# Cutting GpSimd's wide steps, moving one stack of the low-rank part and halving the first weight chunk in a two-layer fp32 kernel

## What was changed

- GpSimd: the step that multiplies out `phase` over 1024 columns, and the one for `mag`, are done in two halves of 512; the 1536-column offset step in three of 512; the three rounding steps over 2112 columns in six rounds of three steps over 352 columns.
- ScalarE: `stack_low(1)` stands ahead of the evictions of group 0 instead of behind them.
- VectorE: `split_x_lo(2, 0)` stands between the four masked copies of `select_low(1)` and its subtraction L766; `split_x_lo(2, 1)` stays behind it.
- The identity products of the fold are issued ahead of the low-rank ones, which have to wait for a load.
- The first weight chunk is added, rounded and waited for in two halves of 256 columns; the semaphore counts of `w_sum` and `w_hi_done` go up by one behind it.

```diff
@@ -210,6 +210,10 @@
             return CH + 2 * g
 
 
+        def w_parts(c):
+            return ((1, slice(0, HALF)), (2, slice(HALF, L))) if c == 0 else ((c + 2, slice(0, L)),)
+
+
         def heads_between(g):
             at = sum(sum(BETWEEN[i]) for i in BETWEEN if i < g)
             a, b, c = BETWEEN.get(g, (0, 0, 0))
@@ -342,17 +346,28 @@
                 tt(o.rearrange("p (h n) -> p h n", n=n), v.unsqueeze(2).to_broadcast([P, H, n]),
                    ramp.unsqueeze(1).to_broadcast([P, H, n]), ALU.mult)
 
+            def outer_halves(o, v, ramp, n):
+                for i in range(2):
+                    hs = slice(i * H // 2, (i + 1) * H // 2)
+                    tt(o.rearrange("p (h n) -> p h n", n=n)[:, hs, :], v[:, hs].unsqueeze(2).to_broadcast([P, H // 2, n]),
+                       ramp.unsqueeze(1).to_broadcast([P, H // 2, n]), ALU.mult)
+
             q_at, u_at, v_at, s_at = 0, NQ, NQ + NP, NQ + 2 * NP
-            outer(phase[:, q_at:u_at], turns[:], ramp_b[:], LB)
+            outer_halves(phase[:, q_at:u_at], turns[:], ramp_b[:], LB)
             outer(phase[:, u_at:v_at], turns[:], ramp_a[:], LA)
             ts(phase[:, v_at:s_at], phase[:, u_at:v_at], shift[:, 1:2], 1.0, ALU.add, ALU.mult)
-            ts(phase[:, q_at:v_at], phase[:, q_at:v_at], shift[:, 0:1], 1.0, ALU.add, ALU.mult)
+            for z in (slice(q_at, NQ // 2), slice(NQ // 2, u_at), slice(u_at, v_at)):
+                ts(phase[:, z], phase[:, z], shift[:, 0:1], 1.0, ALU.add, ALU.mult)
             ts(phase[:, s_at:s_at + H], turns[:], 0.5, 0.0, ALU.mult, ALU.add)
             ts(phase[:, s_at + H:], turns[:], 1.0, 0.0, ALU.mult, ALU.add)
-            ts(whole[:], phase[:], 1.0, ROUND, ALU.mult, ALU.add)
-            ts(whole[:], whole[:], 1.0, -ROUND, ALU.mult, ALU.add)
-            tt(phase[:], phase[:], whole[:], ALU.subtract)
-            outer(mag[:, 0:NQ], re_dta[:], ramp_b[:], LB)
+
+            WIDE = (s_at + 2 * H) // 6
+            for i in range(6):
+                z = slice(WIDE * i, WIDE * i + WIDE)
+                ts(whole[:, z], phase[:, z], 1.0, ROUND, ALU.mult, ALU.add)
+                ts(whole[:, z], whole[:, z], 1.0, -ROUND, ALU.mult, ALU.add)
+                tt(phase[:, z], phase[:, z], whole[:, z], ALU.subtract)
+            outer_halves(mag[:, 0:NQ], re_dta[:], ramp_b[:], LB)
             outer(mag[:, NQ:NQ + NP], re_dta[:], ramp_a[:], LA)
             g.nop().then_inc(k_args, 1)
 
@@ -431,8 +446,9 @@
             def split_chunk_hi(c):
                 act.wait_ge(x0_load[c], 16)
                 s.copy(x_hi[:, 0:GH, cols(c)], x_all[:, 0:GH, cols(c)]).then_inc(x_hi_done, 1)
-                act.wait_ge(w_sum, c + 1)
-                s.copy(w_hi[:, c, :], w_raw[:, c, :]).then_inc(w_hi_done, 1)
+                for n, o in w_parts(c):
+                    act.wait_ge(w_sum, n)
+                    s.copy(w_hi[:, c, o], w_raw[:, c, o]).then_inc(w_hi_done, 1)
 
             for c in range(CH):
                 load_w(c)
@@ -493,10 +509,12 @@
                 elif 1 < g < GROUPS - 1:
                     split_x_hi(g + 1, 0)
                     split_x_hi(g + 1, 1)
-                stack_low(g)
+                if g != 1:
+                    stack_low(g)
                 if g == 0:
                     split_x_hi(2, 0)
                     split_x_hi(2, 1)
+                    stack_low(1)
                 if g == ACT_KGEN:
                     act.wait_ge(k_args, 1)
                     s.activation(half_a[:], half_a[:], ACT.Tanh).then_inc(k_funcs, 1)
@@ -535,13 +553,13 @@
 
 
 
+            pe.wait_ge(consts, 2)
+            for c in range(CH):
+                mm(fold_ps[c][:, cols(c)], ident[:], ident2[:], start=True, stop=False, skip_group_check=True)
             pe.wait_ge(ab_load, 16)
             for c in range(CH):
                 r = slice(RANK * c, RANK * c + RANK)
-                mm(fold_ps[c], ab_raw[r, 0:P], ab_raw[r, P:P + L], start=True, stop=False, skip_group_check=True)
-            pe.wait_ge(consts, 2)
-            for c in range(CH):
-                mm(fold_ps[c][:, cols(c)], ident[:], ident2[:], start=False, stop=True,
+                mm(fold_ps[c], ab_raw[r, 0:P], ab_raw[r, P:P + L], start=False, stop=True,
                    skip_group_check=True).then_inc(folded, 1)
 
             def moving(t, g, c):
@@ -571,8 +589,9 @@
 
             def chunk(c):
                 pe.wait_ge(x_hi_done, c + 1)
-                pe.wait_ge(w_hi_done, c + 1)
                 for d in range(CH):
+                    if c > 0 or d % 2 == 0:
+                        pe.wait_ge(w_hi_done, c + 2 if c > 0 else d // 2 + 1)
                     mm(by_head(y_ps[:, d, :]), w_hi[:, c, cols(d)], moving(x_hi, 0, c), start=(c == 0), stop=False,
                        skip_group_check=True)
                 pe.wait_ge(x_lo_done, c + 1)
@@ -647,7 +666,7 @@
             pe.wait_ge(a_lo_done, 1)
             pe.wait_ge(x_hi_done, CH)
             pe.wait_ge(x_lo_done, CH)
-            pe.wait_ge(w_sum, CH)
+            pe.wait_ge(w_sum, CH + 1)
             for c in range(CH):
                 last = low(0, c)
             last.then_inc(low_done, 1)
@@ -711,12 +730,13 @@
 
                 dve.wait_ge(folded, c + 1)
                 dve.wait_ge(w_load[c], 16)
-                v.scalar_tensor_tensor(w_raw[:, c, :], fold_ps[c], LORA_SCALING, w_raw[:, c, :], ALU.mult, ALU.add)\
-                    .then_inc(w_sum, 1)
+                for _, o in w_parts(c):
+                    v.scalar_tensor_tensor(w_raw[:, c, o], fold_ps[c][:, o], LORA_SCALING, w_raw[:, c, o],
+                                           ALU.mult, ALU.add).then_inc(w_sum, 1)
                 dve.wait_ge(x_hi_done, c + 1)
                 v.tensor_tensor(x_lo[:, 0:GH, cols(c)], x_all[:, 0:GH, cols(c)],
                                 f32(x_hi[:, 0:GH, cols(c)]), ALU.subtract).then_inc(x_lo_done, 1)
-                dve.wait_ge(w_hi_done, c + 1)
+                dve.wait_ge(w_hi_done, c + 2)
                 v.tensor_tensor(w_lo[:, c, :], w_raw[:, c, :], f32(w_hi[:, c, :]), ALU.subtract)\
                     .then_inc(w_lo_done, 1)
 
@@ -762,6 +782,8 @@
                         low_sel[:], lab_mask[rows, :].unsqueeze(1).to_broadcast([RANK, GH, P]),
                         low_ps[rows, g % 2, :].rearrange("p (h b) -> p h b", b=P)).then_inc(low_read, 1)
                     dve.wait_ge(low_read, (NLAB - 1) * g + q + 1)
+                if g == 1:
+                    split_x_lo(2, 0)
                 dve.wait_ge(lowst_hi, g + 1)
                 v.tensor_tensor(low_stack[mid, g % 2, :], low_sel[:].rearrange("r h b -> r (h b)"),
                                 f32(low_stack[0:RANK, g % 2, :]), ALU.subtract).then_inc(lowst_lo, 1)
@@ -785,7 +807,9 @@
                     split_x_lo(1, 0)
                     split_x_lo(1, 1)
                 select_low(g)
-                if 0 < g < GROUPS - 1:
+                if g == 1:
+                    split_x_lo(2, 1)
+                elif 1 < g < GROUPS - 1:
                     split_x_lo(g + 1, 0)
                     split_x_lo(g + 1, 1)
                 if g == MASK_GROUP:
```

## The program it belongs to

```python
# layer 0: a dense layer and a low-rank part chosen by each batch row's label
low   = einsum('bsi,bir->bsr', x, lora_A[label])           # rank 32, 5 labels
x     = x + einsum('bsi,oi->bso', x, W) + 0.5 * einsum('bsr,or->bso', low, lora_B_w)
# layer 1: each head convolved with its own kernel K of length 512
dtA   = A * exp(log_dt)                                    # A complex, 64 states a head
K     = 2 * Re(sum_n Ct[h, n] * exp(dtA[h, n] * l))
y     = causal_conv(x, K) + x * D                          # over l, 512 long
x     = x + where(l < length[b], y, 0)
```

## Baseline

| | us |
|---|---|
| median of 3 executions | 204.57 (203.69 to 205.06) |
| the profiled execution, device time | 203.41 |
| its span, first to last instruction | 201.5 |
| around the span | 1.91 |
| TensorE (PE) busy | 190.2, 94% of the span |
| mean granted clock of TensorE | 0.981 |

### One profiled run, no edit

One profiled execution on the slowest core, in us unless ns is written; L12 is line 12 of the kernel. 1 busy time (PEld: TensorE's weight loads), 2 busy tenths in 40 slices (PEclk: granted clock), 3 DMA queues, 4 the chain that ended last, 5 costly groups with the idle time before them and its releaser, 6 DMA issues.

```text
span 201.5 us, 2654 instructions
## 1 busy us (share of the span) xinstructions
PE 190.2 (94%) x937; PEld 158.6 (79%) x937; DVE 117.8 (58%) x145; ACT 89.6 (44%) x142; POOL 95.5 (47%) x128
## 2 busy tenths in 40 slices
PE   7799999439999999999999999999999999999994
PEld 2388887327888888888877888888999999999994
DVE  0699854964705605605800831568989967677653
ACT  2554236610414973433316231286566656556500
POOL 6058889992000037197000000077959966766700
PEclk9999999958999999999999999999999999999999
DMA  6999970000000000000000330014888888887624
GB/s 208 339 364 428 423 293 0 0 0 0 0 3 0 2 0 2 3 0 0 0 0 7 91 127 0 0 44 135 225 291 288 301 269 297 265 274 237 246 108 156
DMA packets 14654, 27.33 MB, mean 136 GB/s; under 512 B 2450, under 2 KB 4914, under 8 KB 13746
## 3 DMA queue, kind: packets, MB, share of 16 engines
q1 hardware_dynamic: 13922, 25.79, 36.9%
q10 hardware_dynamic: 720, 1.38, 2.0%
HBM read 18.69 MB, written 8.47 MB: 135 GB/s over the span
## 4 chain that ended last, share of the span: by engine, by line
PE 92%; ACT 3%; DVE 2%; issue 2%; ACTq 0%
PE y_ps L561 12%; PE y_ps L562 12%; PE y_ps L563 12%; PE k_ps L625 10%; PE k_ps L627 10%; PE k_ps L626 10%; PE low_ps L555 4%; PE low_ps L556 4%; PE low_ps L557 4%; PE y_ps L568 3%; PE y_ps L576 2%; PE y_ps L584 2%; PE y_ps L580 2%; PE low_ps L534 2%; ACT x_all L467 1%
## 5 line engine op out<-in xcount | busy, mean ns | idle before, releaser
L420 POOL TENSOR_TENSOR t_lo<-w_raw,t_hi 128x512 fp32r<-128x512 f32 x32 | 45.7, 1440 | 51.1 <-ACT t_hi L481 51.0
L761 DVE COPY_PREDICATED low_sel<-lab_mask,low_ps 32x512 f32<-32x512 int32 x32 | 23.4, 731 | 46.9 <-PE low_ps L557 45.9
L625 PE MATMUL k_ps<-xs_hi,t_hi 128*128 128x128 f32 (+3 forms) x130 | 41.6, 320 | 0.2 <-DVE x_all L780 0.2
L627 PE MATMUL k_ps<-xs_lo,t_hi 128*128 128x128 f32 (+3 forms) x130 | 41.7, 321 | 0.0
L626 PE MATMUL k_ps<-xs_hi,t_lo 128*128 128x128 f32 (+3 forms) x130 | 41.5, 319 | 0.0
L561 PE MATMUL y_ps<-x_hi,w_hi 128*128 128x512 f32 x104 | 40.6, 391 | 0.0
L563 PE MATMUL y_ps<-x_lo,w_hi 128*128 128x512 f32 x104 | 40.6, 391 | 0.0
L562 PE MATMUL y_ps<-x_hi,w_lo 128*128 128x512 f32 x104 | 40.6, 390 | 0.0
L771 DVE TENSOR_TENSOR xs_lo<-x_all,xs_hi 128x512 fp32r<-128x512 f32 x32 | 30.3, 953 | 4.9 <-ACT xs_hi L475 4.9
L780 DVE COPY_PREDICATED x_all<-len_mask,k_ps 128x512 f32<-128x512 int32 x31 | 23.2, 748 | 11.8 <-PE k_ps L627 11.5
L467 ACT COPY x_all<-y_ps 128x512 f32<-128x512 f32 x30 | 16.6, 591 | 28.5 <-PE y_ps L568 28.5
(11 more groups left out here) (128 smaller groups left out, 219.5 us busy)
## 6 DMA issues: line engine op xcount, KB each, us to landing
w_raw<-k_pad SPq DMA_DIRECT2D x32, 256.0 KB, 4.2
out<-x_all SPq DMA_DIRECT2D x31, 256.0 KB, 3.6
x_all<-in_xt SPq DMA_DIRECT2D x7, 1024.0 KB, 12.8
w_raw<-in_wt ACTq DMA_DIRECT2D x4, 256.0 KB, 5.4
x_all<-in_xt SPq DMA_DIRECT2D x4, 256.0 KB, 7.1
ab_raw<-in_ab SPq DMA_DIRECT2D x1, 320.0 KB, 3.6
a_raw<-in_a_lab ACTq DMA_DIRECT2D x1, 320.0 KB, 7.5
out<-x_all SPq DMA_DIRECT2D x2, 128.0 KB, 1.7
```

What stands on the lines that cost most here:

```text
L420: g.tensor_tensor(t_lo[:, k % TR, :], t_raw[:, k % RAW, ::-1], f32(t_hi[:, k % TR, :]), ALU.subtract).then_inc(t_lo_done, 1)
L625: mm(o, t_hi[:, u, cols(lag)], xs_hi[:, b, x], start=(lag == 0), stop=False, skip_group_check=True)
L627: return mm(o, t_hi[:, u, cols(lag)], xs_lo[:, b, x], start=False, stop=ends, skip_group_check=True)
L761: v.copy_predicated(low_sel[:], lab_mask[rows, :].unsqueeze(1).to_broadcast([RANK, GH, P]), low_ps[rows, g % 2, :].rearrange("p (h b) -> p ...
```

## Measured

Faster: a run takes 4.5% less time than it did.

| | before | after |
|---|---|---|
| median, us | 204.58 (203.69 to 205.06, 4 executions) | 195.40 (194.63 to 195.57, 4 executions) |
| profiled execution, us | 203.41 | 194.63 |
| its span, us | 201.5 | 192.8 |
| TensorE busy in the span | 190.2, 94% | 187.6, 97% |

The ratio is 0.9549, interval 0.9507 to 0.959: 9.2 us, 4.5%. The forecast was 195.9 in 194.5 to 198.8.

The account below looks back on a forecast made before the run. TensorE, busy 190.2 of 201.5 us, was taken as the bound, so only its idle or low-clock time could go. 203.41 - 7.83 - 0.3 + 0.1 = 195.4, taken as 195.9 for the median; range 194.5 to 198.8, own range 194.6 to 197.2.

Parts of the forecast that it names:

- The hole: TensorE ahead of and in `low_group(2)`, waiting for VectorE's second L750: costs 7.83 us, 6.10 waiting and 1.73 half speed.
- Part 1: The new order on ScalarE and VectorE: group 2's input comes 3.4 us early, so the whole 7.83 us go.
- a guard: GpSimd's pieces limit the wait of L766 in group 2, which with uncut steps could be 4.5 us.
- Each VectorE step waits for one GpSimd step: Two-input VectorE steps wait for the running GpSimd step, then get in ahead of the next; seen three times of three.
- a round: Rival: each two-input VectorE step waits for three GpSimd steps (2.3 us), giving 198.6 us; chance 0.12.
- starving: Rival: GpSimd's next piece always gets in first, VectorE's L766 waits until 50.5, giving 213 us; chance 0.02.
- L766 of group 2: VectorE's subtraction at about 43.9 may wait for one GpSimd piece: 0 to 0.4 us of TensorE's time, 0.1 taken.
- GpSimd's cost: Pieces lengthen GpSimd's run, rounding by 5.3 us; `k_args` comes at 51 to 57, nothing on the path.
- The start: Earlier `low(0)` from the first weight chunk's halves and the fold's new order: 0.3 us, bounds 0 and 0.5.
- the fold's order: Identity products ahead of the low-rank ones at the start: -0.1 to +0.15 us, taken as 0.
- The sum, 195.4: Whole kernel, an execution like the profiled one: 203.41 - 7.83 - 0.3 + 0.1 = 195.4 us.
- the step to 195.9: From profiled execution to median: 196.5 with all of the 1.16 us distance kept, 195.4 with none; 195.9 taken.

Follow-up runs that it names:

- e1: Kernel before with only ScalarE's and VectorE's order changed (stack of group 1 earlier, one L750 ahead of L766): 196.25 us against 203.82.
- e2: Kernel before with only GpSimd's steps cut into pieces, order and start kept: 196.14 us against 203.82.
- e7: Kernel before with only ScalarE's order changed, `stack_low(1)` ahead of group 0's evictions, `split_x_lo(2, 0)` not moved: 196.41 us against 204.60.
- e8: Kernel before with one added wait: GpSimd starts its 2112-column steps only after both L750s of group 2: 196.15 us against 204.60.
- e9: Changed kernel with the old order, pieces and new start kept: 195.57 us against 203.88 for the kernel before.
- e4: Changed kernel with GpSimd's steps whole again, new order and start kept: 196.30 us against 203.82 for the kernel before.
- e5: Kernel before with only the first weight chunk in halves, old fold order kept: 203.35 us against 204.60.
- e6: Kernel before with only the fold's identity products issued ahead of the low-rank ones: 203.93 us against 204.60.
- e3: Kernel before with only the start changed, identity products first and first weight chunk in halves: 203.30 us against 203.82.
- e11: Changed kernel run again unaltered, as base of the third series: 195.68 us against 203.88 for the kernel before.
- e10: Changed kernel with the old start, pieces and new order kept: 195.61 us against 203.88 for the kernel before.

## Review

### Why the prediction was right, point by point

- **The hole, 7.83 us.** Right in size and cause. From the last two products of group 1 to `base_of(2, 0)` it is 11.00 us in the profile of before (37.02 to 48.02) and 3.20 in that of after (36.22 to 39.42): 7.80 less. Kernels that touch nothing else (e1, e2, e7, e8) gain 7.6, 7.7, 8.2 and 8.5 us against their own before, and e8 shows that the meeting with GpSimd's wide steps is the cause.
- **Part 1 alone was given "the whole 7.83 us"**, and the prediction took the pieces for a guard. Measured, the order gets it alone, but so do the pieces (e2), and on top of the pieces the order has no measurable value (e9). The prediction didn't ask what the pieces would do without the order; by its own rows (holds of under 1 us each, second L750 near 37.5) it could have said so.
- **Each VectorE step waits for one GpSimd step.** Right in every profile: in each hold exactly one GpSimd step ended, the longest hold of L766 or L750 beside pieces was 0.8 us, and the two rivals with longer holds (a round, starving) are out.
- **L766 of group 2, 0 to 0.4 us.** In the changed kernel it was held 0.44 us and TensorE did not wait. With whole steps the prediction said up to 4.5 us; e4 had 1.67, and 0.91 us on TensorE: at 43.5 the last of the 2112-column steps was just over, and only the `mag` step held it.
- **GpSimd's cost.** `k_args` at 53.75, in the 51 to 57 forecast; the pieces were a little cheaper than estimated, 0.49 and 0.94 instead of 0.56 and 0.96. ScalarE's Tanh at 58.55 against 59.1. Nothing of it on the path.
- **The start, 0.3 us.** The term that was off in the profile (0.72). 0.60 of it is that the first add began at 5.94 instead of 6.54, and that is not the edit's doing: the add began at 5.63 in e5 with the old order of the fold and at 6.64 in e6 with the new one. The halves are left with 0.12, and with 0.31 in e3, inside the prediction's bounds of 0 and 0.5. The four low-rank products took 1.22 and 0.93 us for their two passes in the profile of before and 0.78 and 0.59 in that of after, but 1.22 and 0.86 in e11, the same program. The landing of the loads adds its own scatter. On the median the start is 0.5 to 1.3 in e3, e5 and e6 and -0.1 in e10 against e11; 0.3 is not refuted and not shown. That the fold's order is worth about nothing was right by e6, whose first product was at 8.13 against 8.03.
- **The sum, 195.4, and the step to 195.9.** Profiled execution against profiled execution, the time fell by 8.78 us, where the terms gave 7.63. The hole gave 7.80, 0.80 came ahead of it (forecast 0.3), L766 of group 2 cost nothing instead of 0.1, and 0.18 came behind the hole, which no term has. The profiled execution of after lies 0.8 below its median, so some of the distance of 1.16 stayed, as was allowed for. The median came out inside the own range of 194.6 to 197.2. That it equals the sum for the profiled execution is luck, since the like-for-like time was 194.63; and run again (e11), the change lay 8.20 us under its own before and not 9.18.

### What to carry to other kernels

When TensorE waits for a VectorE subtraction of two SBUF tensors that lasts several times its usual length, look at what GpSimd runs at that moment before moving anything: one wait on a semaphore that shifts GpSimd's wide steps (e8), cutting them, or giving VectorE its work earlier each took the whole hole, and doing two of them gave no more than one. The sign is VectorE steps of uneven length whose ends come a fixed time behind the end of a GpSimd step (0.5 us for L766 and 1.1 for L750 here). A gain of half a microsecond at a start that hangs on loads can't be read from one profile, as the same program put the same instruction 1.7 us apart.

### What the runs showed of the hardware that I had not expected

- The exchange between VectorE and GpSimd goes in turns even where steps are short and 0.08 us apart: beside pieces VectorE was let in each time, and then GpSimd's next step waited in its turn (a 32-column step of 0.22 us took over 1 us beside an L750). The Trainium skill (SBUF — State Buffer, "Who interferes with whom") says that issue order decides who is blocked. The traces agree as far as one step goes. But in none of the 14 profiles, between 18 and 60 us, did either engine get in twice while the other stood waiting.
- The two passes of the four low-rank products at the start take 0.70 and 0.59 us in some profiles (e5, e7, e9) and 1.22 and 1.06 in others (e1, e2, e8), though the granted clock of that stretch (4 to 7 us) is given as 1.00 in each. The seven warm-up products ahead of them have a pitch of 0.43 us for 512 columns, which is the lower level of 1.2 GHz; so the likely reading, not tested here, is that the clock rises at another time in each execution, in some by 4.3 us and in others only after 6.3, and that the rows of the granted clock don't show this first rise.
